# Graph network, second layer: more scatter groups trail into the node work, and their buffer holds target rows gathered ahead for the third edge stage

### Which function is being tuned?

```python
# layer 1: edges add into their target
h = relu(layernorm(x))
e = (edge_attr @ We1 + be1) @ We2 + be2
pooled = segment_sum(relu(e + h[src]), dst, n)
y = (1 + eps) * h + pooled
x = x + bn(relu(bn(y @ Wm1 + bm1)) @ Wm2 + bm2)
# layer 2: edges read both ends and add into their source
h = relu(layernorm(x))
m = silu(concat([h[src], h[dst], edge_weight]) @ eW1 + eb1)
agg = segment_sum(silu(m @ eW2 + eb2), src, n)
x = x + silu(concat([h, agg]) @ nW1 + nb1) @ nW2 + nb2
```

### What does the change do?

Table `x2` is dropped: the node work of layer 1 stores its rows into the table of sums that it has read (`g.T[1]`). In layer 1 the edge loop now places 16 scatter groups, and 33 trail; their totals have 32 slots in a buffer that outlives the block. The node work adds all 98 biases on VectorE. GpSimd, after its last scatter, gathers the target rows of 32 edge groups (of the first 42, those with `grp % 4 != 3`) into that buffer, each as soon as the node rows that it needs are stored. `edges2` leaves those gathers out and reads the held rows; its loops are written out in full (`in_turn` for `pipeline`). Some tiles share space: `done` with `x_rows`, `base` with the edge rows, `log` with `seed`.

```diff
@@ -235,7 +235,7 @@
         g.ew_rows = table("ew_rows", ET, P)
         g.xs = table("x_src", EDGE_GROUPS * P, J * D)
-        g.X = [a["x"], None, table("x2", NPAD, D), g.T[1]]
+        g.X = [a["x"], None, g.T[1], g.T[1]]
         g.ident = keep("ident", [P, P])
         g.before = keep("before", [P, GROUP])
         g.src = keep("src_key", [P, ET])
@@ -286,6 +286,8 @@
             with ExitStack() as late:
                 q = prepare(nc, a, g, late)
                 edges0(nc, g, q)
+            g.held = early.enter_context(nc.sbuf_tensor("held_rows", [P, TOTALS, J, D], F32))
+            g.gathered_held = early.enter_context(nc.semaphore("gathered_held"))
             edges1_nodes1(nc, g)
             edges2(nc, g)
         with ExitStack() as ahead:
@@ -669,7 +671,7 @@
     return sb, sem, ps
-def edge_space(nc, ctx, phase, gathers, width, totals=RING, ring=RING):
+def edge_space(nc, ctx, phase, gathers, width, totals=RING, ring=RING, total=None):
     sb, sem, ps = makers(nc, ctx, phase)
     q = Parts()
@@ -683,7 +685,7 @@
     q.key = sb("key", [P, 2, J])
     q.totals = totals
     q.to = sb("scatter_to", [P, totals, J], I32)
-    q.total = sb("total", [P, totals, J, width])
+    q.total = sb("total", [P, totals, J, width]) if total is None else total
     q.equal = sb("equal", [P, 2, BLOCKS])
     q.gathered = [sem(f"gathered{b}") for b in range(ring)]
     q.scattered = sem("scattered")
@@ -713,7 +715,7 @@
     return b if s.ring == RING else (RING * i + b) % s.ring
-def pool_edges(pool, s, g_, layer, used, lead=4, extra=0):
+def pool_edges(pool, s, g_, layer, used, lead=4, extra=0, held=()):
@@ -730,7 +732,9 @@
                 pool.wait_ge(rows_read, grp - s.ring + 1)
             settle()
         for j in range(lo, hi):
-            for (of, index), rows in zip(s.gathers, s.rows):
+            for k, ((of, index), rows) in enumerate(zip(s.gathers, s.rows)):
+                if k == 1 and grp in held:
+                    continue
                 pool.indirect_dma_start(rows[:, grp % s.ring, j, :], None, of[:, :],
                                         bass.IndirectOffsetOnAxis(ap=index[:, grp * J + j:grp * J + j + 1], axis=0)
                                         ).then_inc(s.gathered[grp % s.ring], 16)
@@ -756,7 +760,7 @@
             scattered += 1
         gather(grp, J // 2, J)
         if layer == 1:
-            due = scattered < (grp - 2) // 2
+            due = scattered < (grp - 2) * (EDGE_GROUPS - TOTALS + 1) // EDGE_GROUPS
         else:
             due = grp >= lead
         if due:
@@ -1105,8 +1109,15 @@
                                             (2, norm)], RING)
-TOTALS = 24
-BIAS_ON_VECTOR = 46
+TOTALS = 32
+AHEAD = [grp for grp in range(42) if grp % 4 != 3]
+def held_slot(grp):
+    return AHEAD.index(grp) if grp in AHEAD else None
 NR = 8
@@ -1126,7 +1137,7 @@
     with ExitStack() as ctx:
-        s = edge_space(nc, ctx, "edges1", [(g.T[0], g.src_index)], D, TOTALS)
+        s = edge_space(nc, ctx, "edges1", [(g.T[0], g.src_index)], D, TOTALS, total=g.held)
         s.equal_ready = s.to_ready
         sb, sem = s.sb, s.sem
         banks = s.ps("banks", 8)
@@ -1161,8 +1172,8 @@
         t0 = sb("t0", [P, NR, J, D + 1])
         t1 = sb("t1", [P, RING, J, D])
         x1 = sb("x1", [P, NR, J, D])
-        done = sb("done", [P, RING, J, D])
-        base = sb("base", [P, RING, J, D])
+        done = x_rows
+        base = s.rows[0][:, :, :, 0:D]
         guard = sb("guard", [P, NR, J])
         inv = sb("inv", [P, NR, J])
         stats = sb("row_stats", [P, NR, J, 6])
@@ -1170,8 +1181,8 @@
         diff = sb("mean_diff", [P, QUAD * J])
         both = sb("mean_sum", [P, NR // QUAD, QUAD * J])
         var = sb("row_var", [P, NR // QUAD, QUAD * J])
-        log = sb("log_var", [P, QUAD * J])
         seed = sb("root_seed", [P, QUAD * J])
+        log = seed
         tmp = sb("root_tmp", [P, QUAD * J])
         rstd = sb("row_rstd", [P, NR, J])
         shift = sb("row_shift", [P, NR, J])
@@ -1187,6 +1198,7 @@
                 "base_ready", "inv_steps", "u_ready", "exp_ready", "pos_ready", "x1_ready", "moments_counted",
                 "var_steps", "var_ready", "log_ready", "seeded", "root_steps", "shift_ready", "normed", "mixed",
                 "h_turned", "h_copied", "mapped", "mid_ready", "projected", "out_ready"))
+        landed = sem("rows_landed")
         loaded = [sem(f"x_loaded{b}") for b in range(RING)]
         loaded0 = [sem(f"t0_loaded{b}") for b in range(NR)]
         loaded1 = [sem(f"t1_loaded{b}") for b in range(RING)]
@@ -1401,8 +1413,6 @@
             def add_bias(i, b):
                 grp = NR * i + b
-                if grp >= BIAS_ON_VECTOR:
-                    return
                 dve.wait_ge(x1_ready, grp + 1)
                 if grp >= RING:
                     dve.wait_ge(out_ready, grp - RING + 1)
@@ -1495,6 +1505,12 @@
                     sp.wait_ge(out_ready, grp + 1)
                     sp.dma_start(rows(g.X[2], grp), done[:, grp % RING, :, :]).then_inc(stored[grp % RING], 16)
+                def land(i, b):
+                    grp = NR * i + b
+                    sp.wait_ge(stored[grp % RING], 16 * (grp // RING + 1))
+                    sp.sem_inc(landed, 1)
                 in_turn(EDGE_GROUPS, [(0, load_edges), (0, zero_next)], RING)
                 for grp in range(NR):
                     load_t0(grp)
@@ -1502,26 +1518,21 @@
                         load_x(grp)
                 for grp in range(RING):
                     load_t1(grp)
-                in_turn(NODE_GROUPS, [(1, reload), (6, reload_t1), (10, store)], NR)
-                for b in range(RING):
-                    sp.wait_ge(stored[b], 16 * len(range(b, NODE_GROUPS, RING)))
+                in_turn(NODE_GROUPS, [(1, reload), (6, reload_t1), (12, land), (10, store)], NR)
             @block.gpsimd
             def _(pool):
                 pool_edges(pool, s, g, 1, used=(add_ready,))
-                def add_bias(i, b):
-                    grp = NR * i + b
-                    if grp < BIAS_ON_VECTOR:
-                        return
-                    pool.wait_ge(base_ready, BIAS_ON_VECTOR)
-                    pool.wait_ge(x1_ready, min(grp + 6, NODE_GROUPS))
-                    pool.wait_ge(out_ready, grp - RING + 1)
-                    pool.tensor_tensor(base[:, grp % RING, :, :], x1[:, b, :, :], g.c2[:, :, :], ALU.add
-                                       ).then_inc(base_ready, 1)
-                in_turn(NODE_GROUPS, [(6, add_bias)], NR)
                 pool.wait_ge(s.scattered, 16 * J * EDGE_GROUPS)
+                for slot, grp in enumerate(AHEAD):
+                    reach = pool.value_load(g.need[0:1, grp:grp + 1], min_val=1, max_val=NODE_GROUPS)
+                    pool.wait_ge(landed, reach)
+                    pool.sem_inc(s.settled, 1)
+                    for j in range(J):
+                        pool.indirect_dma_start(g.held[:, slot, j, :], None, g.X[2][:, :], bass.IndirectOffsetOnAxis(
+                            ap=g.dst_index[:, grp * J + j:grp * J + j + 1], axis=0)).then_inc(g.gathered_held, 16)
+                pool.wait_ge(g.gathered_held, 16 * J * len(AHEAD))
             @block.vector
             def _(dve):
@@ -1650,10 +1661,10 @@
                     half, n = b // QUAD, b % QUAD + 1
                     batch = (NR // QUAD) * i + half
                     act.wait_ge(var_ready, batch + 1)
+                    if batch >= 1:
+                        act.wait_ge(root_steps, 3 * batch)
                     act.activation(log[:, 0:n * J], var[:, half, 0:n * J], ACT.Ln).then_inc(log_ready, 1)
                     act.wait_ge(log_ready, batch + 1)
-                    if batch >= 1:
-                        act.wait_ge(root_steps, 3 * batch)
                     act.activation(seed[:, 0:n * J], log[:, 0:n * J], ACT.Exp, scale=-0.5).then_inc(seeded, 1)
                 def exps(i, b):
@@ -1703,6 +1714,17 @@
     with ExitStack() as ctx:
         s = edge_space(nc, ctx, "edges2", [(g.X[2], g.src_index), (g.X[2], g.dst_index)], 2 * D)
         sb, sem = s.sb, s.sem
+        def row(k, i, b, j):
+            slot = held_slot(RING * i + b) if k else None
+            return s.rows[k][:, b, j, :] if slot is None else g.held[:, slot, j, :]
+        def counts(i, b):
+            before = sum(grp % RING == b for grp in AHEAD if grp <= RING * i + b)
+            return 16 * J * (2 * (i + 1) - before)
         w = norm_space(sb, 2 * J)
         hT = [sb("hT_src", [P, GROUP]), sb("hT_dst", [P, GROUP])]
         across = sb("keys_across", [P, RING, GROUP])
@@ -1746,11 +1768,11 @@
                                          "(p j) d -> p j d", j=J)).then_inc(nodes_loaded[b], 16)
                 sp.wait_ge(g.tiles_stored, 32)
-                pipeline(sp, EDGE_GROUPS, [(0, load), (2, load_nodes), (4, zero_along(sp, s, g, 3))])
+                in_turn(EDGE_GROUPS, [(0, load), (2, load_nodes), (4, zero_along(sp, s, g, 3))], RING)
```

(22 more changed lines are left out.)

### Where does the old version spend its time?

The page is one execution under the profiler, slowest core; times in us unless marked ns, Lnnn a source line. Parts: engine busy times, 40 slices in busy tenths (PEclk is TensorE's granted clock), DMA queues, the critical chain, the costliest instruction groups (busy, mean ns, idle before and its releaser), DMA issues. The chain is left out here.

```text
span 4233.1 us, 69768 instructions
## 1 busy us (share of the span) xinstructions
PE 3095.1 (73%) x17579; PEld 2526.4 (60%) x17579; DVE 2868.3 (68%) x12346; ACT 2175.5 (51%) x4662; POOL 2789.4 (66%) x2322
## 2 busy tenths in 40 slices
PE   1554334347776778869999999979998587775799
PEld 1543333236665455545666666669998576664698
DVE  3876666468886999966555555456666688865577
ACT  1432222224443788865444444446665455542798
POOL 6777777867787654237777777723344788887443
PEclk8676666567676999999999999989999788976899
DMA  8444444467776887645666666667776233333786
GB/s 329 97 91 91 91 91 90 75 181 204 199 193 156 211 229 211 218 149 127 150 150 150 149 149 147 148 182 245 245 244 191 45 42 43 43 42 34 230 272 232
DMA packets 440753, 652.93 MB, mean 154 GB/s; under 512 B 75786, under 2 KB 229534, under 8 KB 439288
## 3 DMA queue, kind: packets, MB, share of 16 engines
q1 hardware_dynamic: 282344, 468.85, 33.9%
q0 software_dynamic: 156800, 154.58, 23.7%
q10 hardware_dynamic: 1296, 26.16, 1.5%
HBM read 364.71 MB, written 284.62 MB: 153 GB/s over the span
## 5 line engine op out<-in xcount | busy, mean ns | idle before, releaser
L748 POOL DMA_INDIRECT sums<-edges_total,edges_scatter_to x784 | 1262.9, 1611 | 365.0 <-issue 236.0
L155 DVE BATCH_NORM_STATS2 edges_stats<-edges_rows 128x6 f32<-128x128 f32 x980 | 214.6, 281 | 541.5 <-DMA edges_rows<-in_x,dst_index 256.4
L915 PE MATMUL edges_p_tail<-edges_msg,edges_equal 128*128 128x256 f32 (+1 forms) x1960 | 400.9, 370 | 116.2 <-ACT edges_msg L1908 64.1
L205 ACT ACTIVATE edges_rows<-edges_rows,edges_shift,edges_rstd 128x128 f32<-128x128 f32 x980 | 391.5, 480 | 170.6 <-DVE edges_shift L191 111.3
L734 POOL DMA_INDIRECT edges_rows<-sums,src_index x392 | 386.5, 986 | 138.3 <-issue 115.6
L915 PEld LDWEIGHTS edges_p_tail<-edges_msg,edges_equal 128*128 128x128 f32 x1960 | 354.9, 228 | 200.3 <-issue 97.0
L1043 PE MATMUL edges_p_turned<-ident,edges_rows 128*128 128x128 f32 x196 | 54.0, 430 | 483.0 <-ACT edges_rows L205 483.0
L2221 POOL DMA_INDIRECT dst_rows_ahead<-sums,dst_index x196 | 186.0, 949 | 322.2 <-SPq L2206 271.9
L1043 PEld LDWEIGHTS edges_p_turned<-ident,edges_rows 128*128 128x128 f32 x196 | 34.6, 214 | 492.2 <-ACT edges_rows L205 492.2
L734 POOL DMA_INDIRECT edges_rows<-x,src_index x196 | 189.7, 968 | 75.9 <-issue 58.3
L734 POOL DMA_INDIRECT edges_rows<-in_x,src_index x196 | 189.2, 966 | 72.7 <-issue 70.0
(11 more groups left out here) (304 smaller groups left out, 8735.6 us busy)
## 6 DMA issues: line engine op xcount, KB each, us to landing
sums<-zeros SPq DMA_DIRECT2D x192, 264.0 KB
nodes_t<-sums SPq DMA_DIRECT2D x98, 512.0 KB, 3.6
sums<-late_first_zeros ACTq DMA_DIRECT2D x9, 2838.0 KB, 36.3
sums<-zeros SPq DMA_DIRECT2D x192, 133.0 KB
sums<-zeros SPq DMA_DIRECT2D x192, 132.0 KB
edges_t<-sums SPq DMA_DIRECT2D x98, 258.0 KB, 4.1
nodes_t<-sums SPq DMA_DIRECT2D x98, 258.0 KB, 2.9
edges_t<-sums SPq DMA_DIRECT2D x98, 256.0 KB, 2.9
```

The costliest lines, as they stand in the source:

```text
L155: ins = dve.bn_stats(stats[:, k, :], x)
L205: ins = act.activation(x, x, ACT.Relu, bias=w.shift[:, k:k + 1], scale=w.rstd[:, k:k + 1])
L748: pool.indirect_dma_start(table[:, :], bass.IndirectOffsetOnAxis(ap=s.to[:, at, j:j + 1], axis=0), s.total[:, at, j, :], None, compute_op= ...
L915: ins = pe.matmul(to(j), pairs(s.equal[:, b % 2, :], k)[:, j * P:(j + 1) * P], messages(k), start=(k == j), stop=(k == J - 1))
```

### What were the times without the change?

| | |
|---|---|
| median of 3 runs | 4235.42 us (4228.67 to 4243.67) |
| the profiled execution, its own time | 4234.84 us |
| span of its profile | 4233.1 us |
| mean granted TensorE clock | 0.849 |
| busy over the span | PE 73%, PEld 60%, DVE 68%, ACT 51%, POOL 66% |
| one scatter DMA on GpSimd (L748), mean of 784 | 1611 ns |
| one gather DMA on GpSimd in layer 1 (L734, from `sums`), mean of 392 | 986 ns |
| one gather DMA on GpSimd in `edges2` (L734, from `x`), mean of 392 | 968 and 967 ns |
| edges of layer 1, by the windows | about 895 to 1345 us |
| nodes of layer 1 | about 1350 to 1885 us |
| `edges2` | about 1885 to 2795 us |

### Did it help?

The edit saved 1.7% of the run time.

The changed kernel takes 4168.53 us (median of 4 runs, 4151.35 to 4171.18) against 4235.88 us before (4 runs): ratio 0.9832, 95% interval 0.98 to 0.9864. The forecast was 4186 us. The profiled execution is the fastest of the four (span 4149.6 us, against 4233.1 before), so the two traces differ by 83.5 us, more than the 67 us between the medians.

| stage | before | after | difference |
|---|---|---|---|
| edges of layer 1 (first scaled gather to last message addition, VectorE) | 449.0 | 395.1 | -53.9 |
| nodes of layer 1 (from there to the last output addition, VectorE) | 518.2 | 525.9 | +7.7 |
| from there to the first third map of `edges2` (TensorE) | 44.6 | 45.3 | +0.7 |
| `edges2`, first to last third map (TensorE) | 834.0 | 793.4 | -40.6 |

The account below looks back on a forecast made before the run. The prediction took GpSimd to pace both edge stages and VectorE the node stage, with VectorE and TensorE next in the edges of layers 1 and 2: 4235 - 40 + 28 - 37, about 4186 us, range 4155 to 4216.

Parts of the forecast that it names:

- Layer 1's edges: Edge stage of layer 1: seven scatter groups fewer relieve GpSimd of 53 us, VectorE then limits, 40 us gained.
- Layer 1's nodes: Node stage of layer 1: 52 bias additions, 35 us, move to VectorE, which had little idle time; costs 28 us.
- The trail and the gathers ahead: GpSimd beside layer 1's node work: 33 scatter groups 360 us plus 128 gathers 160, 520 us beside about 560, fits.
- quicker start: Start of layer 2's edges: counted, with 49 groups, into that stage's gain of about 37 us.
- way to a slower kernel: Edge stages gain nothing, bias costs 35 us, late trail and gathers delay next stage some 10 us: 4280 us; slower by over 0.3%: 0.04.
- Layer 2's edges: Edge stage of layer 2: GpSimd loses 160 us, but TensorE's 16.53 us a group bounds the gain to about 37 us.

### Why the direction was right and three terms were off

The main cause of the gain is GpSimd's relief in two stages that it paced with indirect DMAs, up to the point where the next engine takes over: in the traces 54 us in layer 1's edges (13 to 16 of them from more slots for totals that wait to be scattered) and 41 us in layer 2's, less 8 us for the bias. The prediction had 40, 37 and 28. The medians give 67 us of gain (4235.9 to 4168.5 us) where 49 were forecast; the traces, which caught the fastest execution of the changed kernel, give 83.5.

*Layer 1's edges: GpSimd relieved of 53 us, VectorE next, 40 gained.* The mechanism was right, the size short: the stage went from 449.0 to 395.1 us, 53.9. The sum left out that the change also enlarges the ring in which a group's finished totals wait for their scatter, from 24 to 32 slots. VectorE had stood 19.2 us before the end of that loop until a slot was free. With the old rate of scatters and 32 slots the stage took 433.2 us, so the slots gave about 16 us and the seven scatter groups 38. The 38 is what the step had asked for. That it is under 53 fits VectorE as the next limit: it is busy 45 us of 50 and, after the first rows, waits for no gathered row. GpSimd has hardly a pause there either, so the two are now nearly in balance.

*Layer 1's nodes: the bias moves 35 us to VectorE, 28 of them paid.* This was the mis-sized term. The stage grew by 7.7 us, and with the bias alone moved in the kernel before it grew by 7.8 and the kernel by 0.18%. The step took GpSimd's additions as free for VectorE where they were. They weren't: 26 of VectorE's instructions were held up by one (0.17 us guards took 0.60, one 0.68 us multiplication 2.25), 12 to 13 us in all. Of the 31 us that the additions cost on VectorE (its instructions overlap a little, so it is less than 35), 13 were paid back as that stretching went, and 10 came out of its idle time.

*The trail and the gathers ahead fit beside the node work, 520 us beside 560.* This step failed by a few us. From the end of the edge work to the last landing the trail and the gathers took about 534 us, and the node work 526, not 560. The trail was shorter than counted (351 us instead of 360), the 128 gathers longer: 178 us, 1.40 each instead of 1.25, as some took up to 2.7 us beside the node work. So GpSimd ends last, and this costs 4.5 us in one trace and 7.5 us in another. `edges2` starts 45 and 48 us after the node work instead of the 41.7 with 21 groups ahead. The quicker start that the prediction counted on is real (its first group needs four gathers instead of eight, 36.2 us to the first third map instead of 39.0), and was spent on this wait. What moves GpSimd's end is the trail of scatters: 7 us between two executions. The prediction had named this wait, of some 10 us, in its way to a slower kernel.

*Layer 2's edges: TensorE at 16.53 us a group bounds the gain, about 37 us of GpSimd's 160.* The limit was right: 834.0 us became 793.4, which is 48 times 16.53. The arithmetic doesn't lead to 37: 0.9 to 1.1 us a group over 49 groups is 44 to 54, and a quicker start adds to that. The stage had taken 17.38 us a group, not 17.6, so the gain is 0.85 us a group, 40.6 in all. That the figure came near was luck. Only 26 us of it were TensorE's waits; 15 us came from its clock, which before had fallen to half eight times, at waits of 2.1 to 3.9 us. Without gathers ahead the stage took 830.8 us, with 21 instead of 32 groups 793.5, so a third of the gathers ahead bought nothing.

That the total lies 18 us from the forecast is in part luck as well. Both gains were set too low and the bias too high, 38 us together. What brings the median back towards the forecast is time that most executions of the changed kernel take and its fastest doesn't. It gave 4151 us once and 4168 to 4171 three times, then 4157 to 4166; only the executions of 4151 and 4157 us have a trace, and by stages these explain each other. Where the others take 10 us more was not seen. GpSimd's late end may be part of it: the kernel with 21 groups ahead, where GpSimd was done 51 us early, took 4145 to 4151 us in four executions. But that isn't shown, as the kernel before, too, spreads from 4226 to 4250 us.

### What carries over to other kernels?

When an engine that paces a stage is relieved, take from the trace the pace of the next engine in a stretch where it doesn't starve, and move only as much work as reaches it: here 21 groups gathered ahead did all that 32 did (4150 us in the median against 4163 to 4169), and the surplus only risked the stage that they were moved into. Work that leaves GpSimd for VectorE costs less than its duration where VectorE's instructions were stretched beside it; look for the longest instance of a short instruction before pricing the move. An engine's waits can cost more than their length: here TensorE's clock fell at them, and 15 of the 41 us that the stage gained are that clock. And list what else a change enlarges: a ring of buffers that fills near the end of a loop is a wait of its own.

### What did the runs show of the hardware?

A GpSimd addition of 128x512 (1.28 us) lengthened VectorE's instructions with two SBUF inputs that started beside it, down to 128x16 (0.18 to 0.51 us), and a one-input TENSOR_SCALAR of 128x8 or 128x16 (0.17 to 0.60 us), up to the addition's end; not its batch statistics (274 to 299 ns over 392 of them), and not additions with one input in PSUM. Where VectorE's two-input instruction had started first, GpSimd's addition took 1.62 us instead. GpSimd's indirect DMAs mostly kept one pace: 0.94 us and 0.30 between for a gather, 1.55 to 1.6 and 0.30 for a scatter. Beside the node work VectorE ran its two-input instructions of 128x512 one behind another, and there single gathers took up to 2.7 us, one of them:

```profile
1683.39 2.62 POOL L1533 DMA_INDIRECT held_rows<-sums,dst_index  x1 [0.30 <-issue]
```

The granted clock of TensorE in layer 1's edges rose from 0.68 to 0.80 in the window at 1200 us, with 222 matmuls instead of 197 in about the same busy time. In layer 2's edges it fell to half for a few us at eight waits of 2.1 to 3.9 us; where those waits went, windows at 0.93 to 0.97 became 1.00.
